# A routing plan between two stages in fewer dependent steps, with its first part moved, a filler on TensorE, and a bias table loaded in three groups

### What is the reference?

```python
x = x + gnn(layernorm(x), adj, W, a)             # x: (32, 256, 128) f32
xf = layernorm(x).reshape(-1, 128)
logits = xf @ Wr + br                            # 64 experts
topk_logits, topk_idx = jax.lax.top_k(logits, 2)
gates = jax.nn.softmax(topk_logits, axis=1)
combine = zeros((T, E)).at[arange(T)[:, None], topk_idx].add(gates)
for e in range(64):
    h = jax.nn.relu(xf @ W1[e] + b1[e])          # 128 -> 256
    y = h @ W2[e] + b2[e]                        # 256 -> 128
    out = out + combine[:, e:e + 1] * y
x = x + out
```

### What does the change do?

The plan gets twelve dependent steps. `half_counts` works out what hangs on the first half alone. The counts per expert come straight from PSUM by a product with the identity and its sum, not by a transpose on TensorE. Products whose result nobody reads (`hold_clock`) stand in TensorE's order ahead of each wait. The gates are worked out while the table is made, the words of the first turn are read once, and `b2` comes in three loads. The tiles in `b2b` are ordered anew for that. The start columns and a zero column are made by GpSimd at the start.

```diff
-PLAN_TILES, PLAN_ROWS = 14, 29
+PLAN_TILES, PLAN_ROWS = 4, 9
+GAP_WARM = (8, 20, 26)
...
+        b2_late = used[0]
...
             load_b2(0, b2_mid)
             sp.wait_ge(lg_done, NG)
             sp.wait_ge(x1_done, NG)
+            load_b2(b2_mid, b2_late)
             sp.wait_ge(counted, 2)
             sp.wait_ge(dest_done, NG)
             sp.wait_ge(gate_sub, 1)
-            load_b2(b2_mid, NE * D)
+            load_b2(b2_late, NE * D)
...
-            sp.wait_ge(table, 2)
+            sp.wait_ge(table_r, 1)
...
+            def ends_of(half):
+                return nc.vector.scalar_tensor_tensor(
+                    out=diag, in0=ps_rank[0:NE, 0, :], scalar=1.0, in1=ident[0:NE, 0:NE],
+                    op0=ALU.mult, op1=ALU.mult, accum_out=end_col[:, half:half + 1])
...
             def half_counts():
                 dve.wait_ge(counted, 1)
-                nc.vector.tensor_copy(ends[:, 0, :], ps_rank[:, 0, :]).then_inc(ends_done, 1)
-                dve.wait_ge(ends_done, 1)
-                nc.vector.tensor_tensor(left_f, ends[0:1, 0, :], starts_a, ALU.subtract)\
-                    .then_inc(left, 1)
+                nc.vector.tensor_tensor(left_f, ps_rank[0:1, 0, :], starts_a, ALU.subtract).then_inc(left, 1)
+                dve.wait_ge(iota_done, 9)
+                ends_of(0).then_inc(ends_done, 1)
...
+                nc.vector.tensor_tensor(n_i[:, :], end_col[:, 0:1], start_col[:, 0:1], ALU.subtract)\
+                    .then_inc(half_plan, 1)
...
+                nc.vector.tensor_scalar(full_i[:, :], n_i[:, :], 7, None, ALU.logical_shift_right)
+                nc.vector.tensor_scalar(rest_i[:, :], n_i[:, :], P - 1, None, ALU.bitwise_and).then_inc(half_plan, 1)
...
+                nc.vector.scalar_tensor_tensor(out=late_more[:, :], in0=rest_i[:, :], scalar=float(P - 1),
+                                               in1=start_col[:, 1:2], op0=ALU.add, op1=ALU.subtract)
+                nc.vector.tensor_tensor(base[:, 1:2], rest_i[:, :], start_col[:, 0:1], ALU.add).then_inc(half_plan, 1)
+                dve.wait_ge(half_plan, 3)
+                nc.vector.tensor_scalar(base[:, 1:2], base[:, 1:2], 1.0 / P, None, ALU.mult).then_inc(half_plan, 1)
...
             dve.wait_ge(counted, 2)
-            nc.vector.tensor_copy(ends[:, 1, :], ps_rank[:, 0, :]).then_inc(ends_done, 1)
...
+            step(ends_of(1))
+            step(nc.vector.tensor_tensor(late_i[:, :], end_col[:, 1:2], late_more[:, :], ALU.add))
             step(nc.vector.tensor_scalar(late_i[:, :], late_i[:, :], 7, None, ALU.logical_shift_right))
...
+            nc.vector.tensor_tensor(ntb[:, :], full_i[:, :], late_i[:, :], ALU.add).then_inc(plan, 1)
...
             dve.wait_ge(tin_ps, 1)
...
+            step(nc.vector.tensor_tensor(edges[:, :], bank[0][0:NE, 256:257].to_broadcast([NE, 3]), back[:, :],
+                                         ALU.subtract))
+            nc.vector.tensor_tensor(row_of[:, :], base[:, :], edges[:, 0:3:2], ALU.subtract).then_inc(plan, 1)
+            made[0] += 1
+            step(nc.vector.tensor_scalar(gm, tnum[:, :], edges[:, 1:2], None, ALU.is_ge))
+            nc.vector.scalar_tensor_tensor(out=oh_a, in0=tnum[:, :], scalar=edges[:, 2:3], in1=gm,
+                                           op0=ALU.is_ge, op1=ALU.subtract).then_inc(hots_done, 1)
+            nc.vector.scalar_tensor_tensor(out=oh_b, in0=tnum[:, :], scalar=edges[:, 0:1], in1=gm,
+                                           op0=ALU.is_lt, op1=ALU.mult).then_inc(hots_done, 1)
...
+            dve.wait_ge(gate_exp, 1)
+            nc.vector.tensor_scalar(gate[:, 0, :], gate[:, 1, :], 1.0, None, ALU.add).then_inc(gate_add, 1)
             dve.wait_ge(table_ps, 1)
...
-            start = words_of(mybir.EngineType.DVE, tile_e[0:1, 0:AHEAD], NE - 1)
+            start = words_of(mybir.EngineType.DVE, tile_e[0:1, 0:UN + AHEAD], NE - 1)
...
-            dve.wait_ge(b2_in, 16 * 2)
+            dve.wait_ge(b2_in, 16 * 3)
...
-                ins = nc.tensor.transpose(bank[0][0:NE, i * P:(i + 1) * P], ends[:, i, :], ident[:, :])
-            ins.then_inc(endT_done, 1)
+            def hold_clock(products):
+                for _ in range(products):
+                    mm(bank[3][:, 0:2 * P], before[:, :], ident[:, :].bitcast(BF16), start=True, stop=True)
+
+            hold_clock(GAP_WARM[0])
             pe.wait_ge(plan, PLAN_TILES)
...
+            mm(bank[0][0:NE, 256:257], upto_e[:, :], ntb[:, :], start=True, stop=True).then_inc(tin_ps, 1)
+            hold_clock(GAP_WARM[1])
+            pe.wait_ge(hots_done, 2)
+            mm(bank[1][0:1, 0:TILES], partb[0:NE, :], oh_a, start=True, stop=True)
+            mm(bank[1][0:1, 0:TILES], partb[0:NE, :], oh_b, **more)
+            pe.wait_ge(plan, PLAN_ROWS + 1)
+            mm(bank[1][0:1, 256:256 + TILES], onecol[0:NE, :], rv_a, start=True, stop=True)
+            mm(bank[1][0:1, 256:256 + TILES], onecol[0:NE, :], rv_b, **more).then_inc(table_ps, 1)
+            hold_clock(GAP_WARM[2])
+            pe.wait_ge(table_e, 1)
```

More of the change, by code:

```diff
@@ L87, in build @@
         wT = early(D)
[L88 to L92, removed]
         mask = early(GT, NN, dt=BF16)
         pad = early(ROW)
-        wr_sb = early(NE)
-        br_sb = early(NE, parts=1)
-        br_parts = [early(NE, dt=BF16, parts=1) for _ in range(3)]
         b1_sb = early(HID, parts=NE)
-        col = early(P)
-        upto = early(P, dt=BF16)
-        onesb = early(P, dt=BF16)
         mean_w = early(P)
@@ L105, in build @@
         starts_b = early(NE, parts=1)
-        topi = early(NT, 9, dt=U32)
         left_f = early(NE, parts=1)
@@ L113, in build @@
         logv_h, y0_h, ysq_h, rstd_h = (early(HT) for _ in range(4))
+        b2_mid = used[0]
+        elu = [early(GT, D) for _ in range(2)]
+        xn2T = [early(NN) for _ in range(2)]
+        wr_sb = early(NE)
+        br_sb = early(NE, parts=1)
+        br_parts = [early(NE, dt=BF16, parts=1) for _ in range(3)]
+        b2_late = used[0]
+        hot = [early(GT, TOPK, NE, dt=BF16) for _ in range(2)]
+        ranks = early(GT, TOPK, NE)
+        col = early(P)
+        upto = early(P, dt=BF16)
+        onesb = early(P, dt=BF16)
+        topi = early(NT, 9, dt=U32)
         top_all = early(NT, 8)
@@ L142, in build @@
         gate = sb("gate", [P, TOPK, NT])
+        start_col = sb("start_col", [NE, 2])
         end_col = sb("end_col", [NE, 2])
[L145 to L154, removed]
-        ntb = sb("ntb", [NE, 1], BF16)
[L156 to L160, removed]
+        n_i, full_i, rest_i, late_i = (sb(f"{s}", [NE, 1], I32) for s in ("n_i", "full_i", "rest_i", "late_i"))
+        late_more = sb("late_more", [NE, 1])
+        ntb = sb("ntb", [NE, 1], BF16)
+        back = sb("back", [NE, 3])
+        edges = sb("edges", [NE, 3])
+        base = sb("base", [NE, 2])
+        row_of = sb("row_of", [NE, 2])
+        upto_e = sb("upto_e", [NE, NE], BF16)
         tnum = sb("tnum", [NE, TILES], BF16)
         wide = sb("wide", [P, 2 * (P + WB + HC * P)])
-        ge, gm, oh_a, oh_b, rv_a, rv_b = (wide[0:NE, i * TILES:(i + 1) * TILES] for i in range(6))
-        oh_sum = ge.bitcast(BF16)[:, 0:TILES]
-        ends = wide[:, 6 * TILES:6 * TILES + 2 * NE].rearrange("p (i e) -> p i e", i=2)
+        rv_a, rv_b = (wide[0:NE, i * TILES:(i + 1) * TILES] for i in range(2))
+        gm, oh_a, oh_b = (wide[0:NE, (4 + i) * TILES // 2:(5 + i) * TILES // 2].bitcast(BF16) for i in range(3))
+        diag = wide[0:NE, 4 * TILES:4 * TILES + NE]
         tile_e = sb("tile_e", [1, TILES], I32)
@@ L221, in build @@
         scattered = [sem(f"scattered{i}") for i in range(NR)]
-        counted, ends_done, endT_done, left, left_done, copied, plan, tin_ps, table_ps, table = (
-            sem(s) for s in ("counted", "ends_done", "endT_done", "left", "left_done", "copied", "plan",
-                             "tin_ps", "table_ps", "table"))
+        counted, ends_done, left, left_done, copied, half_plan, plan, tin_ps, hots_done, table_ps = (
+            sem(s) for s in ("counted", "ends_done", "left", "left_done", "copied", "half_plan", "plan",
+                             "tin_ps", "hots_done", "table_ps"))
+        table_r, table_e = sem("table_r"), sem("table_e")
         gate_sub, gate_exp, gate_add, gate_rec, gates = (
@@ L400, in _ @@
                 .then_inc(iota_done, 1)
+            pool.iota(start_col[:, 0:1], pattern=[[0, 1]], base=PAD_A, channel_multiplier=REG_A, **exact)\
+                .then_inc(iota_done, 1)
+            pool.iota(start_col[:, 1:2], pattern=[[0, 1]], base=PAD_B, channel_multiplier=REG_B, **exact)\
+                .then_inc(iota_done, 1)
+            pool.memset(back[:, 0:1], 0.0).then_inc(iota_done, 1)
             pool.iota(tnum[:, :], pattern=[[1, TILES]], base=0, channel_multiplier=0, **exact)\
@@ L560, in _ @@
             nc.vector.tensor_copy(partb[:, :], part[:, :]).then_inc(consts, 1)
```

(101 more changed lines are left out.)

### What does the profiler show before the change?

One profiled execution on the slowest core, in us unless ns is written; L12 is line 12 of the kernel. 1 busy time (PEld: TensorE's weight loads), 2 busy tenths in 40 slices (PEclk: granted clock), 3 DMA queues, 4 the chain that ended last, 5 costly groups with the idle time before them and its releaser, 6 DMA issues.

```text
span 532.1 us, 14138 instructions
## 1 busy us (share of the span) xinstructions
PE 397.9 (75%) x3154; PEld 357.1 (67%) x3155; DVE 410.9 (77%) x2177; ACT 270.4 (51%) x838; POOL 320.7 (60%) x343
## 2 busy tenths in 40 slices
PE   2799989888988975277988888888988889892000
PEld 1688877777877853077878878887878788781000
DVE  4379999999899986666777768777767677681897
ACT  1498878787778860033545444444535455450000
POOL 1006777776677777426777777777677777775000
PEclk9999999999899975578999999999989999996555
DMA  8999999981344546623333333333333332221997
GB/s 240 269 237 244 276 339 335 343 268 48 90 113 111 123 112 218 209 63 85 98 91 99 99 93 87 99 98 88 91 85 98 84 92 66 51 47 33 353 348 214
DMA packets 102709, 81.64 MB, mean 153 GB/s; under 512 B 11337, under 2 KB 95514, under 8 KB 102418
## 3 DMA queue, kind: packets, MB, share of 16 engines
q1 hardware_dynamic: 91248, 63.72, 46.6%
q0 software_dynamic: 10240, 17.09, 9.9%
q10 hardware_dynamic: 1186, 0.43, 0.4%
HBM read 51.28 MB, written 38.40 MB: 169 GB/s over the span
## 4 chain that ended last, share of the span: by engine, by line
DVE 39%; issue 21%; DMA 14%; PE 8%; DVEq 7%; POOL 7%; ACT 2%; POOLq 1%; ACTq 1%; SPq 0%
DMA expert_results<-tok,dest 10%; DVEq L253 5%; POOL expert_results L417 4%; DVE b2b L624 3%; DVE x_all L917 3%; DVE x_all L922 3%; POOL late_rows L409 3%; DVE stats L650 2%; DVE b2b L705 2%; DVE b2b L637 2%; PE bank L1079 2%; DVE b2b L723 2%; DVE wide L870 2%; DVE tok L905 2%; DVE stats_x L618 2%
## 5 line engine op out<-in xcount | busy, mean ns | idle before, releaser
L417 POOL DMA_INDIRECT expert_results<-tok,dest x192 | 189.6, 987 | 78.5 <-issue 58.5
L1079 PE MATMUL bank<-wide 128*128 128x128 f32 x768 | 126.0, 288 | 28.9 <-DVE wide L870 28.9
L1079 PEld LDWEIGHTS bank<-wide 128*128 128x128 f32 x768 | 103.6, 196 | 36.2 <-DVE wide L870 35.0
L1097 PE MATMUL bank<-w,wide 128*128 x768 | 122.3, 283 | 5.5 <-issue 5.1
L1097 PEld LDWEIGHTS bank<-w,wide 128*128 128x128 f32 x768 | 102.7, 195 | 11.0 <-issue 11.0
L547 ACT ACTIVATE wide<-bank,rden 128x128 f32<-128x128 f32 x192 | 59.9, 363 | 87.0 <-PE bank L1079 81.1
L409 POOL DMA_INDIRECT early_rows<-tok,dest x64 | 65.5, 1024 | 62.4 <-DVE dest L734 47.8
L547 ACT ACTIVATE wide<-bank,negmax 128x128 f32<-128x128 f32 x192 | 60.0, 363 | 60.4 <-PE bank L1079 60.4
L409 POOL DMA_INDIRECT late_rows<-tok,dest x64 | 63.5, 993 | 25.7 <-issue 14.9
L905 DVE TENSOR_TENSOR tok<-bank,b2b 128x128 f32<-128x128 f32 x192 | 55.3, 288 | 29.9 <-DMA expert_results<-tok,dest 27.4
L862 DVE COPY wide<-bank 128x128 f32<-128x128 f32 x192 | 54.7, 285 | 13.2 <-PE bank L1072 6.5
(11 more groups left out here) (165 smaller groups left out, 692.9 us busy)
## 6 DMA issues: line engine op xcount, KB each, us to landing
tok<-late_rows SPq DMA_DIRECT2D x130, 66.0 KB
w1b<-L_ffn_W SPq DMA_DIRECT2D x8, 1024.0 KB
w<-L_ffn_W SPq DMA_DIRECT2D x16, 512.0 KB
w1b<-expert_results SPq DMA_DIRECT2D x8, 1024.0 KB, 11.9
early_rows<-b2b SPq DMA_DIRECT2D x1, 4224.0 KB, 35.9
late_rows<-b2b SPq DMA_DIRECT2D x1, 4224.0 KB, 44.2
late_rows<-early_rows SPq DMA_DIRECT2D x64, 66.0 KB
out<-x_all SPq DMA_DIRECT2D x8, 512.0 KB, 5.9
```

Of the source, the lines that this page charges most:

```text
L417: pool.indirect_dma_start(out=ys, out_offset=bass.IndirectOffsetOnAxis(ap=ydest[k], axis=0), in_=yout[k % NB], in_offset=None, bounds_chec ...
L1079: ins = mm(f_h[q][:, c, :], wbuf[q][:, c * P:(c + 1) * P], xT[q], start=True, stop=True)
L1097: ins = mm(f_y[k % NB], hT[k % 2][:, c, :], w2[:, bass.ds(e[k], 1), c, :], start=(c == 0), stop=(c == HC - 1))
```

### How fast was the old version?

| what | value |
|---|---|
| time, median of 3 runs | 534.15 us (533.95 to 534.66) |
| the profiled execution's own time, and its span | 534.54 us, 532.1 us |
| PE / DVE / ACT / POOL busy, of the span | 75% / 77% / 51% / 60% |
| 180 to 190 us, in the first stage: DVE busy, granted TensorE clock | 9.93 of 10 us, 1.00 |
| 195 to 230 us: granted TensorE clock | 0.50 |
| 300 to 400 us, in the second stage: PE / DVE / POOL busy | 87.0 / 73.3 / 74.9 of 100 us |
| first part of b2: size, issued at, issue to landing | 1805 KB, 202.56 us, 8.5 us |
| second part of b2: size, issued at, issue to landing | 2291 KB, 215.81 us, 9.3 us |
| gate arithmetic on DVE among the first tiles (L880, L882, L884) | 0.19 + 0.55 + 0.22 us |

### What did the forecast say?

The prediction took two chains, scatters and plan, to bound the first expert tile's start. Start -2.7, clock -2, gates and word load -1.5, middle +1 sum to -5.2 us: 529.0 us, between 526.3 and 532.3.

### Did it help?

Faster: a run takes 1.1% less time than it did.

The changed kernel took 528.23 us (median of 4 runs, 526.83 to 529.22) beside 534.4 us of the kernel before: a ratio of 0.9894, 95% interval 0.9858 to 0.993. In a later series, with more runs of the kernel before, it took 525.45 us beside 531.21 us: 0.9868, interval 0.9825 to 0.991. The ratios in this document are estimates with an interval of their own and not the quotient of the two medians, which here is 0.9885 and 0.9892. The profiled execution took 529.22 us and spanned 527.0 us, against 532.1 before.

What follows compares the result with a forecast made beforehand.

Steps and rivals of the forecast that it cites:

- the start: Between last routed group and first expert tile: scatters and plan both shortened to end at 222 to 223, -2.7 us.
- the first tiles': In the first expert tiles: -2 us from a TensorE clock already up, -1.5 us from gates and one word load leaving VectorE.
- the cost in the middle: Middle of the first stage: seven more small VectorE operations, with VectorE nearly full, cost +1 us and shift the scatters after.
- behind the first tiles: Experts' stage after the first tiles: it runs at its own pace and gives nothing of the -5.2 us back.
- Two chains: Ahead of the first expert tile: scatters and plan both end about 225; a shorter plan alone would gain nothing.
- seventeen steps: In the plan, from reading the counts to the second table: seventeen dependent steps of about 0.18 to 0.4 us are lost.
- 5.6 us of products: On TensorE ahead of the table products: 28 clock-holding products at about 0.2 us each, up to 5.6 us, table about 222.5.
- The clock: In the first tiles: the products have TensorE's clock up from 0.5 when the first tile comes, -2 us.
- The gates and the word load: In the first tiles: the gates (0.96 us) and one word load leave VectorE, -1.5 us.

### Why was the prediction right, and where steps of it missed?

**The time.** The prediction said 529.0 us, 5.2 us less, within 526.3 to 532.3; measured were 528.23 us beside 534.4, 6.2 us less (ratio 0.9894, interval 0.9858 to 0.993), and 5.8 us less in a later series (525.45 beside 531.21). That the sum came so near is partly luck: of its terms the start was 0.5 us too small, the first tiles' 1.3 us too large, the cost in the middle 0.9 us too large, and 0.5 us behind the first tiles was not foreseen at all.

**The main cause.** Two chains end together ahead of the first expert tile, and the change shortened both. In the kernel before, the last row scatter took 6.53 us to land beside a 2291 KB load of b2, and landed at 225.3; the table of the plan was written at 225.1. With b2 in three loads, of which 985 KB are left there, and a plan of fewer steps, the scatter landed after 3.0 us and the table was written 7.77 us after the last word conversion in place of 10.68. Counted from the start of the last word conversion of the first stage, the first row load was issued after 11.93 us before, and after 8.75 us with the change: 3.2 us. That both were needed is shown by two kernels. With the whole change but b2 in its old two loads the load came after 11.97 us and the kernel's ratio was 1.001; with the kernel before and only b2 in three loads it came after 11.89 us, ratio 0.9991. With the short plan and the three loads alone, without the products (matmuls whose result nobody reads) and with the gates in their old place, it came after 9.13 us, and the kernel took 528.41 us beside 531.21, ratio 0.9937 (0.9907 to 0.9968): about half of the gain. The prediction had this mechanism as it is, and its size as 2.7 us. Its 2.7 doesn't follow from its own terms, though: seventeen steps of 0.18 to 0.4 us are 3.1 to 6.8 us less, and 5.6 us of products on top would leave the table at 223.9 to 227.6, not at 222.5. Measured, the plan without products is 4.88 us shorter (5.80 against 10.68), and the products give 1.97 us of that back, not 5.6, as they run in part beside VectorE's steps.

**Why the scatter waited.** By the Trainium skill, "DMA: Bandwidth & Descriptors", section "Queues, rings and completion order", each DMA engine goes round between the queues that have work, packet by packet. The traces fit a sharing of the engines but don't show the turns: beside 2291 KB on the other queue the scatter landed after 6.53 to 6.67 us in three traces, beside 985 KB after 3.0 to 3.7 us in five (two of them estimated from SyncE's waits). In the changed kernel, putting b2 back into two loads, with its tiles in the old order, took it from 3.0 to 6.58 us, so it is this load that sets the landing.

**The products.** The prediction expected 28 products ahead of the table to take up to 5.6 us and the table to come at about 222.5. The products took 5.81 us (1.90 and 3.91), VectorE had finished the table's rows at 219.97, TensorE was in the 20 products until 221.76, and the table came at 223.04, or 222.2 by the clock of the kernel before, whose first stage ended 0.84 us sooner. This cost 0.3 us, for the scatters landed only that much sooner; in a second trace of the changed kernel the 20 products took 2.70 us, and the scatter landed last. Without any product the table was there 5.80 us after the last conversion in place of 7.77, and the load still came after 9.05 us, since the scatter landed last.

**The clock.** The prediction gave the upper clock in the first tiles 2 us, from TensorE's full windows at 0.50. This is the term that was mis-sized most: it is 0.7 to 0.8 us. From the row load to the first result scatter the changed kernel took 7.37 and 7.36 us; without products, at clock 0.50 for all but the last 0.2 us of it, 8.15 us, and 8.05 us in the changed kernel with the old b2 loads, where the clock had risen and fallen again in the longer wait. The kernel before with the products alone gained 0.67 us there, and kept the upper clock only until about 229.6, 4.9 us ahead of its first result scatter. A busy TensorE at half its clock was read as if it alone held the chain; but the first 2.87 us of the chain of waits, with products (224.02 to 226.89) and without (219.69 to 222.56), are the issue and the landing of the row loads, and at the upper clock another 1.1 us (227.25 to 228.35) go through VectorE's copies and the waits for them, which at the lower clock are hidden behind TensorE. And the kernel before came back to 1.00 by itself at about 233.7, 2.2 us ahead of its first result scatter. The Trainium skill, "TensorE: Matmul & The Clock Gate", section "What's actually happening" says that activity lifts the throttle, and the traces agree: at 0.50 in 219 to 221, the changed kernel rose to 1.00 at about 221.1, within its 20 dense products (217.85 to 221.76). Without any product the clock stayed at 0.50 until 17 us after the last word conversion, against 5.8 us with them.

**The gates and the word load.** Predicted 1.5 us; measured 1.1 us (9.28 us from load to first scatter with them back, 8.15 without, no products in either), or 1.4 to 1.5 if 9.59 us of the kernel before is set against 8.15 and 8.05. These two were moved together and not told apart.

**The middle.** This step failed outright: seven more small VectorE operations in the middle of the first stage were to cost 1 us, as VectorE was nearly full there. They cost about 0.1 us. From the word conversion of group 15 to that of group 17 it was 14.48 us before and 14.60 after; where the clock did not fall on the way it was 12.33 us without the new operations (one trace) and 12.41 and 12.49 with them. In the old code five operations, each of which waits for the one before, began 0.15 to 0.47 us apart and took 1.33 us to the next other operation; in the new code one of them, a copy, is gone, the independent operations stand between the dependent ones and begin 0.06 to 0.17 us apart, and it is 1.20 us. That VectorE was 9.93 of 10 us busy in 180 to 190 said nothing of these microseconds.

**What came behind.** "Nothing behind the first tiles gives it back" held, but the rest was not the same either: from the first result scatter to the end it took 296.15 us before and 295.61 after. In the three traces with b2 in two loads it was 295.97 to 296.15; in the five with three loads it was 294.14 to 294.56 four times (one of them a second trace of the changed kernel) and 295.61 once. Nearly all of this lies in the first 16 result scatters (22.20 to 22.71 us against 20.96 to 21.12, and 22.08). So the loading of b2 may be worth up to 2.0 us there too; why is not known, and no run was made for it. The errors offset each other: 3.2 + 2.2 + 0.5 = 5.9 us in the pair of traces, where the forecast had 2.7 + 2 + 1.5 - 1 = 5.2.

**Left open.** The products' worth of 0.7 to 0.8 us is read from traces. The times don't bear it out by themselves: 0.9921 (0.9883 to 0.9959) without and 0.9868 (0.9825 to 0.991) with them, on two chips, overlap. Nor do the times show the shorter stretch of the first tiles where the load comes as late as before: the changed kernel with b2 in its old two loads had 8.05 us there in place of 9.59, and its ratio was 1.001 (0.9975 to 1.0044). The scatter landed after 3.0 us in both traces of the changed kernel and after 3.61 and 3.69 us in the two without products; if the products do that, they are worth 0.3 to 0.7 us more, but nothing shows that they do. Whether fewer than 20 would do better was not tried.

### What carries over to other kernels?

Where a stage starts on several waits, look at when each of them ended, not only at the one that the chain names: here two ended within 0.3 us, both had to be cut, and either cut alone measured as nothing. A bulk load that is issued beside the last small transfers of a stage can lengthen their landing (6.5 to 6.7 us beside 2291 KB, 3.0 to 3.7 beside 985 KB); give its part that is free earlier an earlier issue. Small dependent steps can be hidden in each other's gaps almost for free (0.1 us for seven here) even on an engine that looks full, and what a lower TensorE clock costs must be read from the chain, not from TensorE's busy time.

### What did the runs show of the hardware that was not expected?

The executions differ by up to 8 us with nothing changed: the kernel before took 533.95 to 535.23 us in its first four runs and 527.39 to 535.4 in 31 later ones. The traces show where part of it arises. Around 130 us, where the first half's counts are taken, the granted clock fell to 0.50 in some executions and not in others. Windows of the changed kernel, then of the kernel before with b2 in three loads:

```profile
132.00:134.00 2.00, 2.00 (x13) 1.47 (x12) 1.97 (x14) 1.34 (x5) 0.92 (x1) 0.58 0.03 11
134.00:136.00 2.00, 2.00 (x10) 2.00 (x11) 1.79 (x13) 1.49 (x6) 1.39 (x3) 0.50 0.12 38
```

```profile
132.00:134.00 2.00, 2.00 (x19) 1.72 (x17) 1.97 (x13) 1.94 (x8) 0.95 (x1) 1.00 0.01 4
134.00:136.00 2.00, 1.60 (x14) 1.37 (x12) 2.00 (x15) 1.02 (x4) 1.45 (x2) 1.00 0.12 38
```

All eight traces, by how long the clock was at 0.50 between 129 and 140 us (all times in us; "in three" is b2 in three loads):

| trace | at 0.50 | `br` landed to word conversion of group 0 | group 15 to 17 | group 27 to 28 | last conversion starts at |
|---|---|---|---|---|---|
| kernel before | 6.8 | 29.60 | 14.48 | 5.93 | 214.43 |
| before, with products | 6.8 | 28.50 | 14.48 | 5.88 | 213.54 |
| before, b2 in three | none | 29.61 | 12.33 | 4.45 | 210.62 |
| changed kernel | 6.8 | 29.62 | 14.60 | 5.88 | 215.27 |
| changed, only plan and b2 | 6.8 | 29.62 | 14.61 | 5.98 | 215.49 |
| changed kernel, second trace | 3.4 | 28.47 | 12.99 | 5.61 | 212.11 |
| changed, no products | none | 28.50 | 12.41 | 5.60 | 210.64 |
| changed, b2 in two | none | 28.47 | 12.49 | 5.47 | 211.60 |

The fall of the clock goes with 2.1 to 2.2 us between the conversions of groups 15 and 17. Both the kernel before and the changed one had it, so it belongs to neither. Two more differences don't follow the change either: up to the first conversion, where the clock was at 1.00 in all eight, it is 28.5 or 29.6 us, and between groups 27 and 28 it is 4.45 us in one trace, in which the clock fell to 0.50 at about 197 us, and 5.47 to 5.98 in the seven others, in which it had fallen between 190 and 194. The small load of `br` at the start adds to it: it landed after 8.20 to 9.22 us, and the first stage starts with it. Together the end of the first stage moves by up to 4.9 us, which comes near the whole effect of 6: two single executions can hide most of the gain or nearly double it. Why an execution takes one value or the other was not settled.
